# Graph LSTM in passes of two steps: row copies shared by SyncE and ScalarE, the rounded h made by VectorE

## The chip, the cores and the metric

One core of a Trainium2 chip. The metric is the device time of one execution in microseconds. The kernel before takes 1952.23 us, the median of 3 runs (1951.27 to 1952.39).

## What is computed

6250 nodes have a feature row of 128 numbers and 32 neighbours each (200,000 edges). The rows are normalised and passed through a relu; each node's 32 neighbour rows then go through an LSTM of width 128, one neighbour a step, and the last h is projected and added to the node's own row.

```python
h = jnp.maximum(_layernorm(x, axis=-1), 0.0)
seq = h[col].reshape(n, deg, d)
def step(carry, x_t):
    h, c = carry
    gates = x_t @ w_ih.T + h @ w_hh.T + b
    i, f, g, o = jnp.split(gates, 4, axis=-1)
    c = jax.nn.sigmoid(f) * c + jax.nn.sigmoid(i) * jnp.tanh(g)
    h = jax.nn.sigmoid(o) * jnp.tanh(c)
    return ((h, c), None)
out = x + h_last @ w_lin.T + b_lin
```

## The kernel before, in words

First the kernel computes `x_t @ w_ih.T` once for every node and stores it as a table in HBM, one row of 512 numbers (2 KB) a node. From then on a step only fetches table rows and adds `h @ w_hh.T`.

**Units.** The nodes are 48 full tiles of 128 and a tail of 106. Four tiles make a group of 512 columns, so a step has 12 full units and, in its middle (slot 6 of 13), the tail. The order is fixed: step after step, the same groups in each. Step 0 is separate ("raw" units, from the features themselves). All engines run the units in the same order; `k` counts the units of a pass, and a pass (the body of a hardware loop, `passes`, L275) is 4 steps, 52 units. Passes 0 and 7 are written out, 1 to 6 are the loop.

**Getting rows (POOL, L462).** For each full unit POOL issues four indirect gathers, each of 128 rows, into one of 8 slots; a slot is free when PE has used it (`rows_used`). In one unit of a pass, `COPIED_UNIT` (the first unit of its last step), the fourth tile isn't gathered: SP copies it.

**Copies (SP).** SP reads row addresses into registers, up to 16 at once (L353), and issues one DMA for each row (L357): 106 rows of the tail in every step (`copy_tail`) and 32 of the 128 rows of the copied tile (`copy_rows`). It also loads each step's indexes for POOL into `step_idx`, four buffers deep, behind a wait for `rows_used` (L392).

**PE (gate_sums, L575).** A unit has four PSUM banks (forget, input, output, candidate), and units alternate between two sets. For each gate PE transposes the fetched rows into the bank (L597) and adds three products of h and the weights, each split into a rounded high and a low part (L609 to L611): hi x hi, hi x lo of h, lo x hi. It needs the bank free: for the output bank that is `h_lo_ready` of two units before (L571).

**ACT (activations, L754).** For unit k: output gate (L737), tanh of the new cell (L747), then for unit k+1 the tanh of the candidate (L718) and the forget gate (L724), then `round_h` of k, which writes h_hi, h rounded to the matmul format, from the output bank (L751), then the input gate of k+1 (L728). The three gates show as L712.

**DVE (updates, L1046).** For unit k: input part (L1000), new cell (L1015), new h into the output bank (L1029), forget gate x cell of k+1 (L1008), then `low_h`: h_lo = h - h_hi (L1034). In step 1 `add_b_lin` (L929) follows, which adds a bias to 512 columns.

The last step isn't split and has no h_hi and h_lo; each unit's h is projected and added to x instead (L1042).

Of the kernel before, what the change touches and what calls it, by code (L numbers as in the profile page):

```python
# [13 lines left out]
P = 128  # L14
# [3 lines left out]
STEPS = 4  # L18
COPIED_COLUMN = 3
# [10 lines left out]
class Schedule:  # L30
# [22 lines left out]
    def last_step(self, i, k):  # L53
        return isinstance(i, int) and i == self.passes - 1 and k >= self.body - self.width
# [4 lines left out]
    def full(self, i, k):  # L59

        return (STEPS * self.full_width * i + self.full_width * (k // self.width)
                + sum(g != self.tail_group for g in self.groups[:k % self.width]))
# [16 lines left out]
def lstm_gnn(nc, x, steps, tail_steps, w_ih_t, w_hh_t, b_ih, b_hh, w_lin_t, b_lin, out):  # L79
# [7 lines left out]
    assert tail > 0 and full_tiles == 48 and n_steps % STEPS == 0 and n_steps >= 3 * STEPS  # L87
# [12 lines left out]
    COPIED_UNIT = (STEPS - 1) * sched.width  # L100
    assert sched.group(COPIED_UNIT) * TPG + COPIED_TILE == COPIED_COLUMN
    assert STEPS * BIG % SLOTS == 0 and STEPS % 2 == 0
# [5 lines left out]
    n_starts = n_steps + sched.passes  # L108
    tail_starts = nc.dram_tensor("tail_starts", (n_starts, P), I32, kind="Internal").ap()

    with ExitStack() as ctx:
# [62 lines left out]
        step_idx = sb("step_idx", [P, STEPS, n_tiles], I32)  # L174
# [33 lines left out]
        idx_loaded = [sem(f"idx_loaded{s}") for s in range(STEPS)]  # L208
# [36 lines left out]
        copied_landed = sem("copied_landed")  # L245
# [19 lines left out]
        out_stored = sem("out_stored")  # L265

# [21 lines left out]

        def tail_copies(i, s):

            return STEPS // 2 * i + (s + 1) // 2
# [15 lines left out]
        def _(sp):  # L307
# [37 lines left out]
            table_bytes = table.bitcast(U8).rearrange("(a n) b -> a (n b)", a=1)  # L345
# [4 lines left out]

            def copy_some(starts_of, dst_of, r0, r1, landed):

                _, starts = nc.values_load_multi_w_load_instructions(  # L353
                    starts_of(r0, r1), engines=[mybir.EngineType.SP], min_val=0, max_val=(n_nodes - 1) * ROW,
                    skip_runtime_bounds_check_because="the DMA itself checks the address of the row")
                for r, start in zip(range(r0, r1), starts):
                    sp.dma_start(dst_of(r).bitcast(U8), table_bytes[:, bass.ds(start, ROW)]).then_inc(landed, 16)  # L357

            def copy_rows(i, s):
# [7 lines left out]
                for r0 in range(COPIED_ROWS * s, COPIED_ROWS * (s + 1), LOADED):  # L367
                    copy_some(lambda a, b: copied_starts[:, a:b], lambda r: copied_rows[r:r + 1, :],
                              r0, r0 + LOADED, copied_landed)

            def copy_tail(i, s):

                t, buf = STEPS * i + s, s % 2
                if not (isinstance(i, int) and t == n_steps - 1):
                    load_starts(t + 1, 1 - buf)
                sp.wait_ge(row_starts_loaded[buf], 16 * tail_copies(i, s))
# [4 lines left out]
                for r0 in range(0, tail, LOADED):  # L381
                    copy_some(lambda a, b: row_starts[:, buf, a:b], lambda r: tail_rows[r:r + 1, buf, :],
                              r0, min(r0 + LOADED, tail), tail_landed[buf])
# [32 lines left out]
        def _(pool):  # L416
# [16 lines left out]
            def gather(i):  # L433
                for k in range(sched.body):
# [8 lines left out]
                    if sched.is_tail(k):  # L443

                        pool.indirect_dma_start(
                            tail_rows[:, s % 2, :], None, table,
# [24 lines left out]
        def _(pe):  # L471
# [92 lines left out]
            def output_bank_free(i, k):  # L564
# [3 lines left out]
                if sched.last_step(*past):  # L568
                    pe.wait_ge(out_ready, past[1] - (sched.body - sched.width) + 1)
# [5 lines left out]
            def gate_sums(i):  # L575
                for k in range(sched.body):
# [15 lines left out]
                    def rows_in(q):  # L592
                        tiles = ([(tail_rows[0:tail, s % 2, :], tail)] if is_tail
# [20 lines left out]
                    if is_tail:  # L614
                        if first_step:
                            pe.wait_ge(first_tail_landed, 16)
                        else:
                            pe.wait_ge(tail_landed[s % 2], 16 * tail * tail_copies(i, s))
                    else:

                        tiles_a_pass = TPG * (STEPS * BIG // SLOTS)
# [6 lines left out]
                        if is_copied(i, k):  # L628
                            pe.wait_ge(copied_landed, 16 * P * i)
# [33 lines left out]
        def _(act):  # L663
# [89 lines left out]

            def activations(i):  # L754
# [3 lines left out]
                for k in range(sched.body):  # L758
                    activate_output(i, k)
                    tanh_cell(i, k)  # L760
# [14 lines left out]
                    if is_split(i, k):  # L775
# [8 lines left out]
        def _(dve):  # L784
# [252 lines left out]
            def add_projection(k):  # L1037
                g = sched.group(k)
                dve.wait_ge(projected, k - (sched.body - sched.width) + 1)
# [6 lines left out]
            def updates(i):  # L1046
# [3 lines left out]
                for k in range(sched.body):  # L1050
# [4 lines left out]
                    if past and sched.last_step(*past):  # L1055
                        if past[1] == sched.body - sched.width:
# [15 lines left out]
                    if first_pass and k // sched.width == 1:  # L1072
# [46 lines left out]
```

## Time and profile before

| | |
|---|---|
| median of 3 runs | 1952.23 us |
| the profiled execution | 1951.41 us |
| its span, first to last instruction | 1949.6 us |
| mean granted clock of PE | 0.997 |
| POOL, gathers of rows (L462) | 1481, 946 ns each |
| SP, row copies: tail / copied tile | 3286 / 896 |
| ACT, roundings (L751) | 372, 597 ns each |

The profile is of one execution. Its span is 1.8 us shorter than that execution's time. "Busy" counts compute instructions, and for POOL the issuing of gathers; the queues of DMA issues appear as SPq and ACTq. "Idle before" is the time that an engine stood still ahead of an instruction, with what ended it ("issue": nothing that the profile shows).

### The profile page before, as it was taken

The page shows a single profiled execution, that of the slowest core. Times are in us where ns is not written, and L with a number is a line of the kernel's source. Part 1 is how long each engine was busy: PE and PEld are TensorE (multiplying, and loading weights), DVE is VectorE, ACT ScalarE, POOL GpSimd, SP SyncE. Part 2 cuts the span into 40 slices and gives each one's busy share as a digit, 9 for nine tenths or more (in the row PEclk, how much of TensorE's full clock was granted, in tenths as well). Part 3 has the DMA queues.
Part 4 walks back from the last instruction along what each step waited for, and adds up shares of the span by engine and source line. Part 5 has one row for each costly group of instructions (what it writes and reads, how often), then busy time and mean ns, then how long its engine had stood idle before and what let it go on. Part 6 is the DMA issues. An engine that isn't in the chain of part 4 may idle for free.

```text
span 1949.6 us, 42370 instructions
## 1 busy us (share of the span) xinstructions
PE 1873.7 (96%) x11166; PEld 1545.6 (79%) x11166; DVE 1355.2 (70%) x2382; ACT 1412.0 (72%) x2565; POOL 1448.2 (74%) x1536
## 2 busy tenths in 40 slices
PE   8999999999999999999999999999999999999998
PEld 3478888888888887888878788787887878878787
DVE  8877667677676776666767666666666666666665
ACT  5876777777677777777767777677776777777775
POOL 6777777777777777777777777777777777777774
PEclk9999999999999999999999999999999999999999
DMA  9777677777777777777777777777777777777776
GB/s 294 233 208 214 204 216 217 217 216 216 218 217 217 217 216 218 216 217 216 216 218 217 217 217 215 218 216 216 217 216 217 216 216 217 216 217 215 217 223 177
DMA packets 153809, 424.05 MB, mean 218 GB/s; under 512 B 34463, under 2 KB 47210, under 8 KB 153538
## 3 DMA queue, kind: packets, MB, share of 16 engines
q0 software_dynamic: 120096, 391.74, 67.4%
q1 hardware_dynamic: 33292, 29.02, 4.8%
q8 instruction: 98, 1.61, 0.3%
q14 instruction: 173, 1.42, 0.2%
q10 hardware_dynamic: 150, 0.27, 0.1%
HBM read 404.85 MB, written 16.07 MB: 216 GB/s over the span
## 4 chain that ended last, share of the span: by engine, by line
POOL 31%; DVE 21%; issue 20%; ACT 13%; PE 12%; DMA 1%; DVEq 0%; POOLq 0%; ACTq 0%; SPq 0%
POOL rows L462 31%; DVE cell L1015 6%; ACT cell L718 6%; DVE input_part L1000 6%; DVE h_lo L1034 6%; ACT ps L712 5%; PE ps L597 4%; PE ps L609 2%; PE ps L610 2%; PE ps L611 2%; DVE ps L1008 2%; PE ps L486 1%; ACT tanh_c L747 1%; DMA gate_table<-rows 1%; DVE ps L1029 1%
## 5 line engine op out<-in xcount | busy, mean ns | idle before, releaser
L462 POOL DMA_INDIRECT rows<-gate_table,step_idx x1481 | 1400.8, 946 | 456.5 <-issue 444.0
L597 PE MATMUL ps<-ident,rows 128*128 128x128 f32 x5924 | 788.5, 274 | 44.8 <-DMA rows<-gate_table,step_idx 25.0
L597 PEld LDWEIGHTS ps<-ident,rows 128*128 128x128 f32 x5924 | 685.9, 141 | 175.6 <-issue 44.6
L712 ACT ACTIVATE ps<-ps,bias_cols 128x512 f32<-128x512 f32 (+1 forms) x1235 | 757.6, 637 | 46.4 <-PE ps L611 27.4
L609 PE MATMUL ps<-h_hi,w_hh_hi 128*128 128x512 f32 x1488 | 652.6, 439 | 0.0
L611 PE MATMUL ps<-h_hi,w_hh_lo 128*128 128x512 f32 x1488 | 588.8, 396 | 0.0
L610 PE MATMUL ps<-h_lo,w_hh_hi 128*128 128x512 f32 x1488 | 587.9, 395 | 0.0
L747 ACT ACTIVATE tanh_c<-cell 128x512 f32<-128x512 f32 (+1 forms) x416 | 252.1, 606 | 445.1 <-DVE cell L1015 441.4
L1029 DVE TENSOR_TENSOR ps<-ps,tanh_c 128x512 f32<-128x512 f32 x372 | 260.2, 700 | 276.8 <-ACT tanh_c L747 276.7
L1008 DVE TENSOR_TENSOR ps<-ps,cell 128x512 f32<-128x512 f32 (+1 forms) x403 | 268.5, 666 | 188.6 <-ACT ps L712 188.6
L611 PEld LDWEIGHTS ps<-h_hi,w_hh_lo 128*128 128x128 f32 x1488 | 280.0, 188 | 68.8
L610 PEld LDWEIGHTS ps<-h_lo,w_hh_hi 128*128 128x128 f32 x1488 | 283.0, 190 | 34.6
L609 PEld LDWEIGHTS ps<-h_hi,w_hh_hi 128*128 128x128 f32 x1488 | 281.9, 189 | 34.9
L1015 DVE TENSOR_TENSOR cell<-ps,input_part 128x512 f32<-128x512 f32 (+1 forms) x403 | 265.8, 660 | 44.5 <-DVE input_part L1000 3.2
L1000 DVE TENSOR_TENSOR input_part<-ps,cell 128x512 f32<-128x512 f32 (+1 forms) x403 | 262.1, 650 | 36.3 <-ACT ps L712 19.3
L718 ACT ACTIVATE cell<-ps,bias_cols 128x512 f32<-128x512 f32 (+1 forms) x416 | 268.8, 646 | 9.6 <-PE ps L611 8.9
L1034 DVE TENSOR_TENSOR h_lo<-ps,h_hi 128x512 fp32r<-128x512 f32 x372 | 253.5, 682 | 14.7 <-ACT h_hi L751 14.7
L751 ACT ACTIVATE h_hi<-ps 128x512 fp32r<-128x512 f32 x372 | 222.2, 597 | 9.5 <-DVE ps L1029 9.5
L425 POOL DMA_INDIRECT rows<-x,step_idx x48 | 45.7, 953 | 18.6 <-issue 14.3
L486 PE MATMUL ps<-w_ih_sb,feat 128*128 128x512 f32 (+1 forms) x98 | 51.4, 631 | 0.2 <-ACT feat L673 0.2
L597 PE MATMUL ps<-ident,tail_rows 106*128 106x106 f32 x127 | 26.2, 263 | 15.4 <-DVE h_lo L1034 14.8
L605 PE MATMUL ps<-h_tail,w_hh_sb 128*128 128x106 f32 x248 | 38.1, 277 | 0.0
(65 smaller groups left out, 374.7 us busy)
## 6 DMA issues: line engine op xcount, KB each, us to landing
tail_rows<-gate_table SPq DMA_DIRECT2D x3286, 2.0 KB
rows<-gate_table,step_idx POOLq DMA_INDIRECT x1481, 3.8
first_feat<-gate_table SPq DMA_DIRECT2D x896, 2.0 KB
gate_table<-rows SPq DMA_DIRECT2D x49, 256.0 KB
out<-x_sb SPq DMA_DIRECT2D x12, 256.0 KB
x_sb<-x SPq DMA_DIRECT2D x3, 768.0 KB, 10.0
step_idx<-steps SPq DMA_DIRECT2D x32, 24.5 KB, 3.3
rows<-x,step_idx POOLq DMA_INDIRECT x48, 3.5
```

Of the source, the lines that this page charges most:

```text
L462: pool.indirect_dma_start(rows[:, slot, j, :], None, table, bass.IndirectOffsetOnAxis(ap=step_idx[:, s, g * TPG + j:g * TPG + j + 1].bitca ...
L597: last = nc.tensor.matmul(ps[:, base + q, j * P:j * P + m], src[:, q * hid:(q + 1) * hid], ident[0:m, 0:m], start=(j == 0), stop=first_ste ...
L609: nc.tensor.matmul(acc, hi, h_hi[:, g, 0:n], start=False, stop=False, skip_group_check=True)
L610: nc.tensor.matmul(acc, hi, h_lo[:, g, 0:n], start=False, stop=False, skip_group_check=True)
L611: return nc.tensor.matmul(acc, lo, h_hi[:, g, 0:n], start=False, stop=True, skip_group_check=True)
L712: return nc.scalar.activation(bank, bank, ACT.Sigmoid, bias=bias_cols[:, q:q + 1])
L718: nc.scalar.activation(cell[:, GROUPS + k % 2, 0:n], ps[:, 4 * (k % 2) + CAND, 0:n], ACT.Tanh, bias=bias_cols[:, CAND:CAND + 1]).then_inc( ...
L1000: product = nc.vector.tensor_tensor(input_part[:, buf, 0:n], gate, cand, ALU.mult)
L1008: nc.vector.tensor_tensor(gate, gate, cell[:, g, 0:n], ALU.mult).then_inc(forget_part_done, 1)
L1015: nc.vector.tensor_tensor(cell[:, g, 0:n], ps[:, 4 * buf + FORGET, 0:n], input_part[:, buf, 0:n], ALU.add).then_inc(cell_ready, 1)
L1029: nc.vector.tensor_tensor(dst, gate, tanh_c[:, buf, 0:n], ALU.mult).then_inc(h_computed, 1)
L1034: nc.vector.tensor_tensor(h_lo[:, g, :], ps[:, 4 * (k % 2) + OUTPUT, :], h_hi[:, g, :].bitcast(F32), ALU.subtract).then_inc(h_lo_ready, 1)
```

## The change

A pass has two steps (26 units) in place of four; passes 1 to 14 are the loop. One tile of every pass is copied: tile 11, the last of unit 15, that is, of the third unit of the second step. SP copies 64 of its rows, 32 in each step; ACT copies the other 64, between its output gate and its tanh of the cell, either reading up to 16 addresses or issuing four DMAs in a unit: rows 64 to 91 of the next pass's tile in the units behind 15, the other 36 of the pass's own in the units ahead of it. `step_idx` is two buffers deep, so SP's wait for `rows_used` is for the step before the last. Before SP loads the next addresses it waits until ACT has read its share. From step 1 on `round_h` isn't called on ACT; in `low_h` DVE makes h_hi itself by a `tensor_copy` from the output bank, ahead of the subtraction, which waits for it. The roundings of step 0 stay on ACT.

```diff
-STEPS = 4
-COPIED_COLUMN = 3
+COPIED_COLUMN = 11
...
-        self.body = STEPS * self.width
-        self.passes = n_steps // STEPS
+        self.body = 2 * self.width
+        self.passes = n_steps // 2
...
-    COPIED_TILE = TPG - 1
-    COPIED_ROWS = P // STEPS
+    COPIED_UNIT, COPIED_TILE = 15, TPG - 1
+    SP_ROWS = P // 2
...
-        step_idx = sb("step_idx", [P, STEPS, n_tiles], I32)
+        step_idx = sb("step_idx", [P, 2, n_tiles], I32)
...
             def copy_rows(i, s):
 
                 if s == 0:
...
-                for r0 in range(COPIED_ROWS * s, COPIED_ROWS * (s + 1), LOADED):
-                    copy_some(lambda a, b: copied_starts[:, a:b], lambda r: copied_rows[r:r + 1, :],
-                              r0, r0 + LOADED, copied_landed)
+                half = SP_ROWS // 2
+                for r0 in range(half * s, half * (s + 1), LOADED):
+                    _, starts = nc.values_load_multi_w_load_instructions(
+                        copied_starts[:, r0:r0 + LOADED], engines=[mybir.EngineType.SP],
+                        min_val=0, max_val=(n_nodes - 1) * ROW,
+                        skip_runtime_bounds_check_because="the DMA itself checks the address of the row")
+                    for r, start in enumerate(starts, r0):
+                        sp.dma_start(copied_rows[r:r + 1, :].bitcast(U8), table_bytes[:, bass.ds(start, ROW)]
+                                     ).then_inc(copied_by_sp, 16)
 
...
             def copy_tail(i, s):
 
-                t, buf = STEPS * i + s, s % 2
+                t = 2 * i + s
                 if not (isinstance(i, int) and t == n_steps - 1):
-                    load_starts(t + 1, 1 - buf)
-                sp.wait_ge(row_starts_loaded[buf], 16 * tail_copies(i, s))
+                    load_starts(t + 1, 1 - s)
+                sp.wait_ge(row_starts_loaded[s], 16 * (i + s))
                 sp.sem_inc(tails_cleared, 1)
 
                 wait_from_one(sp, tail_used, t - 1)
                 sp.sem_inc(tails_cleared, 1)
...
             def load_steps(i):
-                for s in range(STEPS):
-                    first = isinstance(i, int) and i == 0
-                    if first and s == 0:
+                for s in range(2):
+                    if isinstance(i, int) and i == 0 and s == 0:
                         continue
-                    if not first:
-
-                        sp.wait_ge(rows_used, sched.full(i, sched.width * s) - (STEPS - 1) * sched.full_width)
-                    if not (first and s == 1):
-                        sp.dma_start(step_idx[:, s, :], steps[bass.ds(STEPS * i + s, 1), :, :].rearrange("a p n -> p (a n)")
+
+                    wait_from_one(sp, rows_used, sched.full(i, sched.width * s) - sched.full_width)
+                    if isinstance(i, int) and 2 * i + s == 2:
+                        wait_from_one(sp, tail_used, 1)
+                    if not (isinstance(i, int) and i == 0):
+                        sp.dma_start(step_idx[:, s, :], steps[bass.ds(2 * i + s, 1), :, :].rearrange("a p n -> p (a n)")
                                      ).then_inc(idx_loaded[s], 16)
                     copy_tail(i, s)
-                    if not first:
+                    if not (isinstance(i, int) and i == 0):
                         copy_rows(i, s)
-                if not (isinstance(i, int) and i == sched.passes - 1):
+                if isinstance(i, int) and i == 0:
+                    load_copied_starts(1)
+                elif not isinstance(i, int):
+
+                    sp.wait_ge(act_starts_read, i)
+                    sp.sem_inc(tails_cleared, 1)
                     load_copied_starts(i + 1)
...
                         if is_copied(i, k):
-                            pe.wait_ge(copied_landed, 16 * P * i)
+                            pe.wait_ge(copied_by_sp, 16 * SP_ROWS * i)
+                            pe.wait_ge(copied_by_act, 16 * (P - SP_ROWS) * i)
...
+            copy_units = [k for k in range(sched.body) if not sched.is_tail(k) and k != COPIED_UNIT]
+            copy_work, r0 = {}, SP_ROWS
+            for units, blocks in (([k for k in copy_units if k > COPIED_UNIT], (16, 12)),
+                                  ([k for k in copy_units if k < COPIED_UNIT], (16, 16, 4))):
+                for block in blocks:
+                    copy_work[units.pop(0)] = ("read", r0, r0 + block)
+                    for r in range(r0, r0 + block, TPG):
+                        copy_work[units.pop(0)] = ("issue", r, r + TPG)
+                    r0 += block
+            assert r0 == P
...
+            def copy_rows(i, k):
+                after = k > COPIED_UNIT
+                if k not in copy_work or (isinstance(i, int) and (i == 0 and not after or i == sched.passes - 1 and after)):
+                    return
+                what, r0, r1 = copy_work[k]
+                if what == "read":
+                    if r0 == SP_ROWS:
+                        act.wait_ge(copied_starts_loaded, 16 * (i + 1))
+                        act.sem_inc(copies_cleared, 1)
+
+                        act.wait_ge(rows_used, sched.full(i, COPIED_UNIT) + 1)
+                        act.sem_inc(copies_cleared, 1)
+                    _, starts = nc.values_load_multi_w_load_instructions(
+                        copied_starts[:, r0:r1], engines=[mybir.EngineType.Activation],
+                        min_val=0, max_val=(n_nodes - 1) * ROW,
+                        skip_runtime_bounds_check_because="the DMA itself checks the address of the row")
+                    starts_read.update(zip(range(r0, r1), starts))
+                    if r1 == P:
+                        act.sem_inc(act_starts_read, 1)
+                    return
+                for r in range(r0, r1):
+                    act.dma_start(copied_rows[r:r + 1, :].bitcast(U8), table_bytes[:, bass.ds(starts_read[r], ROW)]
+                                  ).then_inc(copied_by_act, 16)
+
             def activations(i):
                 if isinstance(i, int) and i == 0:
                     activate_cand(0, 0)
                     activate_input(0, 0)
                 for k in range(sched.body):
                     activate_output(i, k)
+                    copy_rows(i, k)
                     tanh_cell(i, k)
                     following = sched.following(i, k)
...
-                    if is_split(i, k):
+
+                    if is_split(i, k) and sched.first_step(i, k):
                         round_h(i, k)
...
             def low_h(i, k):
                 g = sched.group(k)
+                if not sched.first_step(i, k):
+                    dve.wait_ge(h_computed, sched.unit(i, k) + 1)
+                    nc.vector.tensor_copy(h_hi[:, g, :], ps[:, 4 * (k % 2) + OUTPUT, :]).then_inc(h_hi_ready, 1)
                 dve.wait_ge(h_hi_ready, sched.full(i, k) + 1)
                 nc.vector.tensor_tensor(h_lo[:, g, :], ps[:, 4 * (k % 2) + OUTPUT, :], h_hi[:, g, :].bitcast(F32),
                                         ALU.subtract).then_inc(h_lo_ready, 1)
```


## Rows read from the trace of the kernel before

**Rows 1.** The page, part 1: busy time, share of the span and instructions, by engine

```profile
PE 1873.7 (96%) x11166; PEld 1545.6 (79%) x11166; DVE 1355.2 (70%) x2382; ACT 1412.0 (72%) x2565; POOL 1448.2 (74%) x1536
```

**Rows 2.** Groups of instructions, POOL, 225 to 1930 us: busy, mean ns; idle before

```profile
L462 POOL DMA_INDIRECT rows<-gate_table,step_idx x1362 | 1287.8, 946 | 415.2 <-issue 409.1 <-PE ps L597 6.1
```

**Rows 3.** Timeline of ACT, one unit from 999.9 us: start, duration, instruction, idle before

```profile
999.88 0.63 ACT L747 ACTIVATE tanh_c<-cell 128x512 f32<-128x512 f32 x1 [1.17 <-DVE cell L1015]
1000.41 0.67 ACT L718 ACTIVATE cell<-ps,bias_cols 128x512 f32<-128x512 f32 x1
1000.98 0.65 ACT L712 ACTIVATE ps<-ps,bias_cols 128x512 f32<-128x512 f32 x1
1001.55 0.60 ACT L751 ACTIVATE h_hi<-ps 128x512 fp32r<-128x512 f32 x1
1002.03 1.25 ACT L712 ACTIVATE ps<-ps,bias_cols 128x512 f32<-128x512 f32 x2
1004.44 0.63 ACT L747 ACTIVATE tanh_c<-cell 128x512 f32<-128x512 f32 x1 [1.17 <-DVE cell L1015]
```

**Rows 4.** Timeline of DVE, the same unit

```profile
1001.67 0.70 DVE L1008 TENSOR_TENSOR ps<-ps,cell 128x512 f32<-128x512 f32 x1 [0.43 <-ACT ps L712]
1002.28 0.68 DVE L1034 TENSOR_TENSOR h_lo<-ps,h_hi 128x512 fp32r<-128x512 f32 x1
1002.87 0.68 DVE L1000 TENSOR_TENSOR input_part<-ps,cell 128x512 f32<-128x512 f32 x1
1003.66 0.69 DVE L1015 TENSOR_TENSOR cell<-ps,input_part 128x512 f32<-128x512 f32 x1
```

**Rows 5.** The chain of waits, pieces one, two and four steps apart: start, duration, what

```profile
318.77 1.14 ACT ps L712 x2
...
433.60 1.13 ACT ps L712 x2
...
551.84 1.14 ACT ps L712 x2
```

**Rows 6.** Timeline of DVE in step 1, where one more operation follows h_lo

```profile
125.43 0.68 DVE L929 TENSOR_TENSOR x_sb<-x_sb,b_lin_all 128x512 f32<-128x512 f32 x1
126.03 0.68 DVE L1000 TENSOR_TENSOR input_part<-ps,cell 128x512 f32<-128x512 f32 x1
```

**Rows 7.** Timeline of ACT in step 1, the same unit

```profile
127.60 0.63 ACT L747 ACTIVATE tanh_c<-cell 128x512 f32<-128x512 f32 x1 [1.77 <-DVE cell L1015]
```

**Rows 8.** Lines 879 and 884: duration in ns (min/median/max), first and last start

```profile
L879 DVE TENSOR_SCALAR first_feat<-ps x12: 657/680/683, 60.8 to 102.3; 128x512 f32<-128x512 f32 x12
...
L884 DVE CAST w_hh_hi<-w_hh_sb x1: 501/501/501, 48.1 to 48.1; 128x512 fp32r<-128x512 f32 x1
```

**Rows 9.** Timeline of DVE around a tail unit

```profile
1014.85 0.27 DVE L1008 TENSOR_TENSOR ps<-ps,cell 128x106 f32<-128x106 f32 x1
1015.61 0.69 DVE L1034 TENSOR_TENSOR h_lo<-ps,h_hi 128x512 fp32r<-128x512 f32 x1 [0.49 <-ACT h_hi L751]
```

**Rows 10.** Timeline of SP's queue, one step

```profile
978.59 0.36 SPq L394 DMA_DIRECT2D step_idx<-steps  x1
...
1025.15 11.57 SPq L357 DMA_DIRECT2D first_feat<-gate_table  x32
1036.98 0.37 SPq L394 DMA_DIRECT2D step_idx<-steps  x1
```

**Rows 11.** Line 353, SP's reads of addresses: duration in ns (min/median/max)

```profile
L353 SPq TENSOR_LOAD <-copied_starts x56: 1135/1237/1415, 249.9 to 1855.4; - x56
```

**Rows 12.** Waits: us in total, times, longest; "issue" is no releaser seen

```profile
DVE input_part L1000 <- issue: 16.1, 5, 3.7
...
ACT ps L712 <- issue: 13.2, 5, 3.2
```

**Rows 13.** Timeline of ACT: first tanh of the cell in step 16 and in step 31

```profile
990.74 0.63 ACT L747 ACTIVATE tanh_c<-cell 128x512 f32<-128x512 f32 x1 [1.51 <-DVE cell L1015]
...
1882.54 0.64 ACT L747 ACTIVATE tanh_c<-cell 128x512 f32<-128x512 f32 x1 [1.17 <-DVE cell L1015]
```

More of the change, by code:

```diff
@@ L53, in last_step @@
     def last_step(self, i, k):
-        return isinstance(i, int) and i == self.passes - 1 and k >= self.body - self.width
+        return isinstance(i, int) and i == self.passes - 1 and k >= self.width
     def unit(self, i, k):
@@ L86, in lstm_gnn @@
     tail = n_nodes - full_tiles * P
-    assert tail > 0 and full_tiles == 48 and n_steps % STEPS == 0 and n_steps >= 3 * STEPS
+    assert tail > 0 and full_tiles == 48 and n_steps % 2 == 0 and n_steps >= 6
     TPG = 4
@@ L207, in lstm_gnn @@
         biases_loaded = sem("biases_loaded")
-        idx_loaded = [sem(f"idx_loaded{s}") for s in range(STEPS)]
+        idx_loaded = [sem(f"idx_loaded{s}") for s in range(2)]
         ones_set = sem("ones_set")
@@ L349, in load_copied_starts @@
                              ).then_inc(copied_starts_loaded, 16)
[L351 to L357, printed above, removed]
             def copy_rows(i, s):
@@ L385, in load_steps @@
+                    for r, start in zip(range(r0, r1), starts):
+                        sp.dma_start(tail_rows[r:r + 1, s, :].bitcast(U8), table_bytes[:, bass.ds(start, ROW)]
+                                     ).then_inc(tail_landed[s], 16)
             def load_steps(i):
-                for s in range(STEPS):
-                    first = isinstance(i, int) and i == 0
-                    if first and s == 0:
+                for s in range(2):
+                    if isinstance(i, int) and i == 0 and s == 0:
@@ L568, in output_bank_free @@
                 if sched.last_step(*past):
-                    pe.wait_ge(out_ready, past[1] - (sched.body - sched.width) + 1)
+                    pe.wait_ge(out_ready, past[1] - sched.width + 1)
                 elif is_split(*past):
@@ L592, in rows_in @@
                     def rows_in(q):
-                        tiles = ([(tail_rows[0:tail, s % 2, :], tail)] if is_tail
+                        tiles = ([(tail_rows[0:tail, s, :], tail)] if is_tail
                                  else [(copied_rows if is_copied(i, k) and j == COPIED_TILE else rows[:, slot, j, :],
@@ L752, in round_h @@
                                      ).then_inc(h_hi_ready, 1)
+            copy_units = [k for k in range(sched.body) if not sched.is_tail(k) and k != COPIED_UNIT]
[8 more added lines that the diff above has]
+            assert r0 == P
+            starts_read = {}
+            def copy_rows(i, k):
[9 more added lines that the diff above has]
+                        act.sem_inc(copies_cleared, 1)
+                    _, starts = nc.values_load_multi_w_load_instructions(
+                        copied_starts[:, r0:r1], engines=[mybir.EngineType.Activation],
+                        min_val=0, max_val=(n_nodes - 1) * ROW,
+                        skip_runtime_bounds_check_because="the DMA itself checks the address of the row")
+                    starts_read.update(zip(range(r0, r1), starts))
[5 more added lines that the diff above has]
+                                  ).then_inc(copied_by_act, 16)
             def activations(i):
@@ L1038, in add_projection @@
                 g = sched.group(k)
-                dve.wait_ge(projected, k - (sched.body - sched.width) + 1)
+                dve.wait_ge(projected, k - sched.width + 1)
                 tiles = slice(g * TPG, g * TPG + TPG) if g < BIG else slice(full_tiles, n_tiles)
@@ L1055, in updates @@
                     if past and sched.last_step(*past):
-                        if past[1] == sched.body - sched.width:
+                        if past[1] == sched.width:
                             dve.wait_ge(residual_ready, GROUPS)
@@ L1071, in updates @@
                         low_h(i, k)
-                    if first_pass and k // sched.width == 1:
+                    if first_pass and k >= sched.width:
                         add_b_lin(sched.group(k))
@@ L1103 @@
         "steps": steps,
-        "tail_steps": np.concatenate([steps[:, :, -1], steps[STEPS - 1::STEPS, :, COPIED_COLUMN]]),
+        "tail_steps": np.concatenate([steps[:, :, -1], steps[1::2, :, COPIED_COLUMN]]),
         "w_ih_t": np.ascontiguousarray(reorder(L0_gnn_w_ih).T),
```

28 lines of the change are left out of this document (14 added, 14 removed).

## The prediction, made before the changed kernel ran

> **What bounds the kernel now.** I read the page's busy shares first [rows 1]: they say little, since PE shows 96% but POOL, DVE and ACT each show over 70%. So I went on to the groups of instructions on POOL. From 225 us to 1930 us POOL issues 1362 gathers and does nothing else: (1287.8 + 415.2) / 1362 = 1.25 us each, and its waits for a free slot are 6.1 us in all [rows 2]. A step takes 47.75 gathers on average, 59.7 us. POOL therefore sets the end.
>
> Close behind it runs a second limit, which decides this case. The timelines of ACT and DVE over one full unit, k to k+1, are to be read as one ring [rows 3, 4]: tanh of k on ACT (999.88), tanh of the next candidate (1000.41), forget gate (1000.98); that lets DVE go on with forget x cell (1001.67), then h_lo of k (1002.28), input part (1002.87), new cell (1003.66), and that releases the next tanh on ACT (1004.44). Nothing of PE stands in the ring, every link starts within 0.1 us of the end of the one before or overlaps it, and one turn is 4.56 us. ACT's rounding of h (1001.55) is not in the ring: it lies beside forget x cell, and ACT then still idles 1.17 us for the new cell. A step of twelve such units and a tail is 57.4 us in the chain of waits: (433.60 - 318.77) / 2 [rows 5]. While POOL's head start of eight slots lasts, the ring sets the pace, after that POOL does; the two differ by only 59.7 - 57.4 = 2.3 us a step.
>
> **The change, part by part.**
>
> *One more gather in two steps is replaced.* Eight fewer in the whole program (15 copied tiles, not 7): 8 x 1.25 = 10 us off POOL [rows 2], worth something only while POOL is the bound.
>
> *The rounding moves from ACT to DVE, into the ring.* In `low_h` the copy stands between forget x cell of k+1 and h_lo of k, both in DVE's queue, and h_lo reads its result. What an extra DVE operation at this place costs, the trace shows: in step 1 `add_b_lin` runs right behind h_lo, 125.43 to the next start at 126.03, 0.60 us [rows 6], and ACT's wait for the cell grows from 1.17 to 1.77 us [rows 3, 7], the same 0.60: the ring pays all of it. For the copy itself the nearest rows are a one-input operation that reads PSUM, relu at 680 ns, and the same cast from SBUF, 501 ns [rows 8]. It reads PSUM, so I take 0.68 us. Then h_lo waits for it: where an operation reads the result of the one before (input part to new cell), start to start is 1003.66 - 1002.87 = 0.79 us; where it doesn't, 1002.28 - 1001.67 = 0.61 us [rows 4]. So the copy adds 0.79 us to the ring, between bounds of 0.61 (cast as short as from SBUF, or nothing for reading the result) and 0.79; I take 0.79, because duration (0.68) and dependence are both those of that pair. The Trainium skill, VectorE: DVE Perf Modes, section "The DRAIN you can't avoid", says that copies with a semaphore after each one take as long as without, that is, that the dependence costs nothing extra. By that rule this term would be 0.61 and the sum the first rival's; the rows here show 0.18 us more for a read of the result.
>
> Twelve units a step have the copy. Eleven pay 0.79. The one ahead of the tail pays less: its h_lo waits today 0.49 us for ACT's rounding [rows 9], after a forget x cell of 0.27 us; the copy would start some 0.2 us into that operation and put h_lo at about 1015.84 where 1015.61 stands, 0.23 us later. A step: 57.4 + 11 x 0.79 + 0.23 = 66.3 us, 8.9 more.
>
> *ACT loses the rounding and gains row copies.* Losing it is worth nothing, as ACT idles anyway. Issues stand between the output gate and the tanh: four DMAs in each of 16 units of a pass, or one read of up to 16 starts in each of 5. On SP, 32 such rows with one read in them take 11.57 us [rows 10] and a read 1.24 us [rows 11]: (11.57 - 1.24) / 31 = 0.33 us a row, 1.33 us for four. The gap that hides them grows to 1.17 + 0.48 (rounding start to input gate start [rows 3]) + 0.79 = 2.44 us. Taken at nothing; if ACT issued at over 0.61 us a row, the rest would be on the ring (a rival). The last four rows go out just ahead of the tanh of unit 12. PE cannot read them in unit 15 before it has filled the output bank of unit 14, which waits for h_lo of unit 12, over 3 us after that tanh; landing is cover enough.
>
> *SP.* It does 106 + 32 rows a step as before, 1036.98 - 978.59 = 58.4 us [rows 10], but no longer runs ahead freely: with two index buffers it starts step t when PE has finished step t-2, and it waits once a pass for ACT's last read, in unit 11. At 66.3 us a step it has 8 us to spare, and indexes and tail land in the step ahead of their use. At nothing; at POOL's pace of 59.4 us that cover would be gone.
>
> *Passes of two steps.* At a jump back DVE sits idle with nothing to wait for, 16.1 us in 5 jumps, up to 3.7 us; ACT 13.2 us beside it [rows 12]. By the chain, a pass is 551.84 - 318.77 = 233.07 us [rows 5], that is 4 x 57.4 + 3.4. Jumps go from 5 to 13. Cost of one in the new kernel: between 0 and 3.4 + 2.6 (ACT's stall behind DVE's, not beside it); I take 3.4, since every jump shown cost about that. The Trainium skill, Runtime: NRT & Kernel Launch, section "Instruction fetch mechanics", says that a taken branch stalls unless its target lies in the two pages held; a body half as long might lie there. The rows agree that long bodies stall; none shows this engine jump in a short one.
>
> **Sum.** Step 16 begins (its first tanh) at 990.74 us, and the last step at 1882.54 of a span of 1949.6 [rows 13]. Steps 1 to 15 cost 15 x 8.9 = 134 more, with 7 jumps in place of 3, 13.6: 1138. Steps 16 to 30 at 66.3, no longer held by POOL, with 6 jumps: 995 + 20 = 1015, 2153. The last step has no rounding: 67, 2220. The execution's time is 1.8 us above its span (1951.41), and the median of the runs 0.8 above that: 2222.
>
> **Rivals.**
>
> *The copy costs only 0.61.* For: the cast of 501 ns [rows 8]; against: the pair at 0.79 [rows 4]. Eleven units save 0.18 and the tail's neighbour about as much, 2.2 us a step, 65 in 30: 2157.
>
> *The shorter body does not stall at the jump.* For: it is half as long. Against: DVE and ACT stall at all five jumps [rows 12]. 13 x 3.4 = 44 less: 2178. With both of these together, 2113.
>
> *ACT's issues spill into the ring.* From 0.61 us a row on. At twice SP's price, 4 x 0.67 = 2.66 against 2.44, 0.22 us in 16 units of 15 passes, 53 us: 2275. For: two engines issue at once; against: SP's even pace.
>
> *The copy hides and POOL stays the bound: faster.* DVE idles 0.43 us a unit ahead of forget x cell [rows 4]; if the copy found room there, the ring would stay at 57.4 + 1.7 for half a jump, under POOL's 59.4, and the 10 us would show: 1942. It decides if the copy adds under 0.02 us a unit to the ring. Against: that stretch lies ahead of the copy in DVE's queue, and `add_b_lin` at the same place hid nothing. That the change didn't move the rounding at all would also end here, or, with SP at (2 x 58.4 + 3.4) / 2 = 60.1 us a step, at no change, 1952.
>
> **Chances.** Forecast 0.62; copy at 0.61, 0.12 (both savings together in it, 0.03); no stall at jumps 0.13; spill 0.07; faster 0.04; no change 0.02. The range runs from the first rival with a little of the second, 2150, to 13 stalls of 2.6 us more, 2260; outside lie the last three cases and both savings, 0.16. A measurement tells about 0.2%, 4 us, from no change: faster 0.04, same 0.02, slower 0.94.
>
> **What would show it.** A ring of 5.35 us: tanh to tanh on ACT, its wait for the cell near 1 us after the issues, the cast on DVE at 0.68 with 0.79 to h_lo; POOL idle for slots by PE in most units; 13 idle stretches of DVE with no releaser, some 3.5 us each; SP waiting for rows_used each step. I am wrong if POOL still runs without gaps, if a unit stays near 4.6 us, or if PE waits for the copied rows.

## The result and the profile after

The changed kernel takes 2152.14 us (median of 4 runs, 2151.68 to 2156.00), the kernel before 1951.97 us on the same chip. The ratio is 1.1031, with a 95% interval of 1.1018 to 1.1044: 10.3% slower. The forecast was 2222 us, 70 too many. The profiled execution took 2156.0 us.

The page of the changed kernel, from its first line, part 1 and part 3:

```profile
span 2153.8 us, 45402 instructions
...
PE 1933.6 (90%) x11166; PEld 1582.1 (73%) x11166; DVE 1596.5 (74%) x2742; ACT 1216.1 (56%) x2205; POOL 1441.0 (67%) x1528
...
q14 instruction: 120, 0.98, 0.2%
q8 instruction: 16, 0.26, 0.0%
```

Against [rows 1], DVE has 360 instructions more and ACT 360 fewer: the roundings moved. POOL is still busy for about 1440 us, now of a longer span. The two "instruction" queues bring program code (packets, MB, share); they matter below.

One unit of ACT's timeline (start, duration, instruction, idle before), then the waits (total, times, longest):

```profile
1013.23 0.63 ACT L755 ACTIVATE tanh_c<-cell 128x512 f32<-128x512 f32 x1 [1.75 <-DVE cell L1063]
1013.77 0.67 ACT L726 ACTIVATE cell<-ps,bias_cols 128x512 f32<-128x512 f32 x1
1014.34 1.23 ACT L720 ACTIVATE ps<-ps,bias_cols 128x512 f32<-128x512 f32 x2
1015.43 0.23 ACTq L797 DMA_DIRECT2D first_feat<-gate_table  x1
1015.48 0.66 ACT L720 ACTIVATE ps<-ps,bias_cols 128x512 f32<-128x512 f32 x1
1015.75 0.86 ACTq L797 DMA_DIRECT2D first_feat<-gate_table  x3
1018.52 0.63 ACT L755 ACTIVATE tanh_c<-cell 128x512 f32<-128x512 f32 x1 [2.38 <-DVE cell L1063]
```

```profile
ACT tanh_c L755 <- DVE cell L1063: 876.9, 403, 3.0
...
POOL rows L469 <- PE ps L604: 201.2, 97, 7.2
...
ACT ps L720 <- PE ps L618: 23.5, 42, 1.2
```

From tanh to tanh a unit now takes 1018.52 - 1013.23 = 5.29 us, where it took 4.56 [rows 3]. ACT waits 2.38 us for the new cell, where it waited 1.17. The four row DMAs go out beside the input gate and at the start of that wait: the first at 1015.43, the last done at 1016.61, while the new cell ends at 1018.42. And POOL, which in the stretch of [rows 2] waited 6.1 us in all for a free slot, now waits 167.4 us in that stretch and 201.2 us in the whole span: the ring sets the end.

DVE over the same unit:

```profile
1015.02 0.70 DVE L1056 TENSOR_TENSOR ps<-ps,cell 128x512 f32<-128x512 f32 x1 [0.42 <-ACT ps L720]
1015.63 0.68 DVE L1083 CAST h_hi<-ps 128x512 fp32r<-128x512 f32 x1
1016.34 0.69 DVE L1085 TENSOR_TENSOR h_lo<-ps,h_hi 128x512 fp32r<-128x512 f32 x1
1016.95 0.68 DVE L1048 TENSOR_TENSOR input_part<-ps,cell 128x512 f32<-128x512 f32 x1
1017.73 0.69 DVE L1063 TENSOR_TENSOR cell<-ps,input_part 128x512 f32<-128x512 f32 x1
```

Set beside [rows 4], the copy is one more link: it starts 0.61 us after forget x cell, as h_lo did, and h_lo comes 0.71 us behind it, not 0.79. The other links are as they were; input part to new cell is still 0.78. The two idle stretches of DVE ahead of its waits on ACT, 0.42 and 0.76 us a unit, are as long as before: none of the copy found room there.

Two more readings. From the first tanh of one step to that of the next, an undisturbed step is 57.23 us before (291.71 to 348.94) and 65.32 after (843.15 to 908.48), 8.1 more: 11 x 0.72 + 0.13 for the tail. And the waits of the changed kernel hold no row over 0.4 us in which DVE or the gates of ACT idle with no releaser, which were 16.1 and 13.2 us in five jumps [rows 12]: neither engine of the ring stalls at the 13 jumps back of the new loop. (SP, outside the ring, still does: 3.5 us lie between its last issue of a pass, at 1155.84, and the first of the next, at 1159.31.) The code queues fit this: q8 fell from 98 packets to 16, q14 from 173 to 120, with more jumps.

### The profile page after: what moved, and what is told of

Its sections match the earlier page's. It is cut to its first block, busy times and chain, and to the rows that moved or that the text cites. A ratio compares the mean times of both kernels' runs of the same rounds, so it can differ in the third digit from the quotient of the medians.

```text
span 2153.8 us, 45402 instructions
## 1 busy us (share of the span) xinstructions
PE 1933.6 (90%) x11166; PEld 1582.1 (73%) x11166; DVE 1596.5 (74%) x2742; ACT 1216.1 (56%) x2205; POOL 1441.0 (67%) x1528
## 4 chain that ended last, share of the span: by engine, by line
DVE 39%; issue 27%; ACT 18%; PE 8%; ACTq 6%; DMA 1%; DVEq 0%; SPq 0%
DVE cell L1063 12%; DVE input_part L1048 11%; DVE h_hi L1083 11%; ACT ps L720 9%; ACT cell L726 7%; ACTq L797 4%; PE ps L604 2%; DVE h_lo L1085 2%; DVE ps L1056 2%; ACTq L788 2%; ACT tanh_c L755 2%; PE ps L616 1%; PE ps L617 1%; PE ps L493 1%; PE ps L618 1%
## 5 line engine op out<-in xcount | busy, mean ns | idle before, releaser
L604 PE MATMUL ps<-ident,rows 128*128 128x128 f32 x5892 | 838.7, 279 | 123.3 <-DVE h_lo L1085 120.9
L604 PEld LDWEIGHTS ps<-ident,rows 128*128 128x128 f32 x5892 | 700.8, 143 | 278.3 <-DVE h_lo L1085 174.8
L720 ACT ACTIVATE ps<-ps,bias_cols 128x512 f32<-128x512 f32 (+1 forms) x1235 | 722.7, 634 | 26.5 <-PE ps L618 23.5
L616 PE MATMUL ps<-h_hi,w_hh_hi 128*128 128x512 f32 x1488 | 660.4, 444 | 0.0
L617 PEld LDWEIGHTS ps<-h_lo,w_hh_hi 128*128 128x128 f32 x1488 | 288.0, 194 | 33.0
L616 PEld LDWEIGHTS ps<-h_hi,w_hh_hi 128*128 128x128 f32 x1488 | 287.6, 193 | 33.6
L1083 DVE CAST h_hi<-ps 128x512 fp32r<-128x512 f32 x360 | 245.0, 681 | 0.0
L604 PEld LDWEIGHTS ps<-ident,tail_rows 106*128 106x128 f32 x127 | 18.8, 148 | 89.6 <-DVE h_lo L1085 84.6
```

The lines of the kernel that those rows point to most:

```text
L604: last = nc.tensor.matmul(ps[:, base + q, j * P:j * P + m], src[:, q * hid:(q + 1) * hid], ident[0:m, 0:m], start=(j == 0), stop=first_ste ...
L616: nc.tensor.matmul(acc, hi, h_hi[:, g, 0:n], start=False, stop=False, skip_group_check=True)
L617: nc.tensor.matmul(acc, hi, h_lo[:, g, 0:n], start=False, stop=False, skip_group_check=True)
L720: return nc.scalar.activation(bank, bank, ACT.Sigmoid, bias=bias_cols[:, q:q + 1])
L1083: nc.vector.tensor_copy(h_hi[:, g, :], ps[:, 4 * (k % 2) + OUTPUT, :]).then_inc(h_hi_ready, 1)
```

## The experiments

The theory: the copy on DVE is the whole loss, through the ring, at its place in DVE's queue. The rivals: the shorter passes or ACT's copies do part of it; a unit is longer for another reason than the copy. Then two sizes to settle, the jumps' and the copy's.

**1. The change without the rounding's move.**

```diff
-                    if is_split(i, k) and sched.first_step(i, k):
+                    if is_split(i, k):
                         round_h(i, k)
...
-                if not sched.first_step(i, k):
-                    dve.wait_ge(h_computed, sched.unit(i, k) + 1)
-                    nc.vector.tensor_copy(...)
```

> The changed kernel with the rounding of h back on ScalarE; passes of two steps and shared copies stay. Theory (the copy inside the ACT-DVE ring is the whole loss): a unit falls from 5.29 us to about 4.57, a step to 57.2 us plus what ACT's issues spill into the 1.17 us gap; then POOL (47.5 gathers x 1.25 = 59.4 us a step) or SP (58.4 us and half a jump) sets the pace: 1940 to 1980 us. Rival (ACT's issues and SP's shorter lead carry a good part of the loss): a step stays above 61 us and the time above 2010 us.

Measured: 1983.82 us, ratio 1.0167 [1.0150, 1.0184], 4 us above the range expected; the unit is back at 4.57:

```profile
1215.67 0.63 ACT L755 ACTIVATE tanh_c<-cell 128x512 f32<-128x512 f32 x1 [0.95 <-DVE cell L1063]
...
1220.24 0.63 ACT L755 ACTIVATE tanh_c<-cell 128x512 f32<-128x512 f32 x1 [0.98 <-DVE cell L1063]
```

So 168 of the 200 us lost go with the move. But it stays 32 us above the kernel before, and two rows of its waits, which the changed kernel lacks, say where:

```profile
PE ps L604 <- DMA first_feat<-gate_table: 41.0, 13, 4.8
...
ACT ps L720 <- issue: 28.0, 13, 2.5
```

PE waits once a pass for the copied rows, and ACT stalls at each of the 13 jumps. SP's queue over one pass, by its index loads:

```profile
1141.54 0.36 SPq L396 DMA_DIRECT2D step_idx<-steps  x1
...
1204.12 0.36 SPq L396 DMA_DIRECT2D step_idx<-steps  x1
...
1262.60 0.36 SPq L396 DMA_DIRECT2D step_idx<-steps  x1
```

A pass of SP takes 121.06 us, more than POOL's two steps (95 x 1.25 = 118.8); 4.2 us of it lie between its last issue of the pass, at 1199.94, and the next index load, where SP stalls at its own jump. With the ring fast again, SP is the bound, which edit 9 tests: at a step of 65 us its time was hidden, as the prediction said, and at 60 the cover is gone.

**2. The rounding's move alone**, in the kernel before with its passes of four steps: the reverse of edit 1.

> The kernel before, passes of four steps and copies by SP alone, with only the rounding moved to VectorE. Theory: a unit of 5.29 us as in the changed kernel, a step of 65.3 us, and stalls of about 3.4 us at each of the 5 jumps back, visible as idle time of VectorE without a releaser; no issues on ACT, so about 10 us less for those: 2152 - 10 + 17 = 2159 us. Rival (the body's length has nothing to do with the stalls, they vanish because the ring has become slower): no stalls at the jumps and 2142 us. Rival (issues on ACT are a good part of the loss): clearly under 2120 us.

Measured: 2171.17 us, ratio 1.1128 [1.1109, 1.1146], unit 5.29. The move alone loses more than the whole change. The difference is the jumps, which stall here; DVE at one of them:

```profile
578.51 0.69 DVE L1037 TENSOR_TENSOR h_lo<-ps,h_hi 128x512 fp32r<-128x512 f32 x1
582.17 0.69 DVE L1000 TENSOR_TENSOR input_part<-ps,cell 128x512 f32<-128x512 f32 x1 [2.97 <-issue]
```

Five jumps cost some 3 us each, about 16 of the 19 us between this kernel and the changed one. In passes of four steps DVE stalls at a jump with or without the copy; in passes of two it doesn't. So it wasn't the slower ring that made its stalls vanish.

**3. The copy at another place**: right behind the new h, ahead of forget x cell, where DVE waits for ACT.

```diff
                     new_h(i, k)
+                    if is_split(i, k) and not sched.first_step(i, k):
+                        high_h(i, k)
```

> The changed kernel with VectorE's rounding placed right behind new_h, ahead of forget x cell of the next unit, where VectorE idles 0.43 us. Theory (only the part of the copy that lies in the ring costs): new_h to copy 0.73, copy to forget x cell 0.61, so forget x cell starts 0.20 us later than in the kernel before and a unit is 4.77 us, a step about 59.5; then POOL or SP is level with the ring: 1955 to 1995 us. Rival (one more operation on VectorE costs its whole time wherever it stands, or VectorE's load counts): a unit of 5.2 to 5.3 us and 2120 to 2155 us.

Measured: 1988.68 us, ratio 1.0188 [1.0171, 1.0205]; unit 4.77.

```profile
1012.18 0.70 DVE L1077 TENSOR_TENSOR ps<-ps,tanh_c 128x512 f32<-128x512 f32 x1 [0.76 <-ACT tanh_c L755]
1012.92 0.69 DVE L1082 CAST h_hi<-ps 128x512 fp32r<-128x512 f32 x1
1013.52 0.69 DVE L1056 TENSOR_TENSOR ps<-ps,cell 128x512 f32<-128x512 f32 x1
1014.12 0.68 DVE L1087 TENSOR_TENSOR h_lo<-ps,h_hi 128x512 fp32r<-128x512 f32 x1
```

The same instruction, as long, costs the ring 0.20 us a unit here and 0.72 in the change: from new h to forget x cell it is 1.34 us, where 1015.02 - 1013.89 = 1.13 had to pass for ACT's forget gate anyway. So most of the 10% is the place in the queue and not the work. The ring is still 0.20 us a unit longer than with ACT's rounding, but the times of edits 1 and 3 overlap (1983.0 to 1989.4 and 1985.5 to 1991.5 us): neither is shown to be the faster.

**4. No tile copied**: all 48 gathers on POOL in every step, no row copies by SP or ACT; the rounding stays on DVE.

> The changed kernel without the copied tile: POOL gathers all 48 tiles of a step (60.0 us of 65.4), SP copies only the tail, ACT issues nothing. Theory (ACT's issues cost only what steps over 65.32 us show, 0.34 us a step): 2152 - 10 = 2142 us, all steps 65.32 us. Rival (ACT's queue is on the path, as its 6% of the chain of waits suggests): up to 6% less, 2020 to 2110 us.

Measured: 2155.99 us, ratio 1.1050 [1.1032, 1.1069]. A miss: ACT issues nothing now and the time is no lower. The copies on ACT cost the ring nothing, and the rival of a spill falls. Steps 2 to 30 of the changed kernel are 65.56 us in the mean and not 65.32 (now and then 66.58), and 65.49 here, so ACT's issues are not the reason. The timeline shows where the rest lies: in the unit behind the tail, 3.63 us when undisturbed and 3.86 in the mean. In the steps of 66.58 a gate of ACT waits 1.2 us for PE there, the longest of the waits for PE shown above. Why PE is late at that place stays open.

**5. The copy made by another operation**: adding a tile of zeros in place of the cast, to see whether the 0.71 belongs to the kind of operation.

> The changed kernel with VectorE's copy replaced by the addition of a tile of zeros, two inputs in place of one, same result. The copy to h_lo is 0.71 us from start to start, input part to new cell 0.78, both with the reading of the result. Theory (an operation with two inputs lets its reader start 0.07 us later): addition to h_lo 0.78 us, a unit of 5.36 us, 24 us more, 2170 to 2185 us. Rival (the place in the program decides, or what the reader reads): unit 5.29 us, 2150 to 2158 us.

Measured: 2157.09 us in a single run. DVE:

```profile
1015.42 0.68 DVE L1087 TENSOR_TENSOR h_hi<-ps,zeros 128x512 fp32r<-128x512 f32 x1
1016.13 0.69 DVE L1092 TENSOR_TENSOR h_lo<-ps,h_hi 128x512 fp32r<-128x512 f32 x1
1016.74 0.68 DVE L1052 TENSOR_TENSOR input_part<-ps,cell 128x512 f32<-128x512 f32 x1
1017.53 0.69 DVE L1067 TENSOR_TENSOR cell<-ps,input_part 128x512 f32<-128x512 f32 x1
```

Still 0.71, and 0.79 in the pair below. The kind doesn't matter; the theory behind this run falls.

**6. A second wait at h_lo.** What the pair has and the copy lacks is a second wait. An added wait for `input_summed` at h_lo was to show it.

> The changed kernel with a second semaphore wait on h_lo (for the input sums of the next unit, there in time by then). In the changed kernel the copy to h_lo is 0.71 us from start to start, input part to new cell 0.78, with equal durations; the new cell waits for two semaphores, h_lo for one. Theory (the second wait is the 0.07 us that the prediction took for the price of reading the result): copy to h_lo 0.78 to 0.79 us, a unit of 5.36 us, 29 steps x 11 or 12 x 0.07 = 24 us more, about 2176 us. Rival (the difference lies in what is read, the new cell reads PSUM and SBUF written by others): no change, 2150 to 2157 us.

Measured: 2153.80 us, ratio 1.1038 [1.1021, 1.1055], no change. The added wait ended up on a register instruction ahead of the cast and not at h_lo, so this run tells nothing for or against.

**7. The two waits of the new cell, the other way round.**

```diff
-                dve.wait_ge(forget_part_done, sched.recurrent(i, k) + 1)
                 dve.wait_ge(input_part_done, sched.unit(i, k) + 1)
+                dve.wait_ge(forget_part_done, sched.recurrent(i, k) + 1)
```

> The changed kernel with the two waits of the new cell in the other order in the code. In its trace the wait for VectorE's own result of just before (input part) is an instruction of its own, 0.04 us after that result, and the new cell starts 0.06 us after it; where the wait is on the operation itself (copy to h_lo) the start comes 0.03 us after the result. In the run with two waits on h_lo the second wait had landed on a register instruction ahead of the copy, so it tested nothing. Theory (the 0.07 us is that separate instruction): now the wait for forget x cell, long over, is the separate one; input part to new cell falls to 0.71 us, a unit to 5.22, a step by 13 x 0.07 = 0.9 us, the whole by 27 us: about 2125 us. Rival (the 0.07 us belongs to the operations): 2150 to 2156 us.

Measured: 2134.68 us, ratio 1.0943 [1.0926, 1.0960]; unit 5.22.

```profile
1011.24 0.68 DVE L1048 TENSOR_TENSOR input_part<-ps,cell 128x512 f32<-128x512 f32 x1
1011.95 0.69 DVE L1063 TENSOR_TENSOR cell<-ps,input_part 128x512 f32<-128x512 f32 x1
```

Now this pair, too, is at 0.71, and 17 us are gone by the order of two lines. Here the new cell's operation carries one of its two waits, the one written first; the other one is an instruction of its own. In the changed kernel line 1062 is the wait for the input part, and its view shows:

```profile
L1062 DVEq EVENT_SEMAPHORE  x403: 21/21/21, 112.0 to 2146.9; - x135
```

As the code stands, that instruction holds the wait that ends last, for the input part. Swapped, it holds the wait for forget x cell, which ended long ago. So the 0.79 that the prediction took from [rows 4] is 0.61 for a next operation that needs nothing of the one before, 0.10 for waiting for its result and reading it (no run parts the two), and 0.07 to 0.08 for a late wait that stands by itself. The copy pays the first two. The run gained less than the 27 us expected: steps 2 to 30 fell by 0.70 us in the traces (65.56 to 64.86) and not by 0.9, in part because the unit behind the tail, where ACT waits for PE, grew from 3.86 to 3.95 us in the mean.

The Trainium skill, VectorE: DVE Perf Modes, section "The DRAIN you can't avoid", says that a semaphore after each copy costs nothing extra. Where the next operation waits for the result and reads it, the rows here show 0.10 us more (0.71 against 0.61), and 0.13 from new h to the copy in edit 3 (0.74); the prediction put that at 0.18.

**8. Rounding on ACT, ACT padded, and no copies: what decides the stall at the jump.** Two kernels. The first is the change with one tiny activation a unit added on ACT, into a column that nothing reads, where ACT has room:

```diff
                     copy_rows(i, k)
+                    nc.scalar.activation(pad[:, k:k + 1], bias_cols[:, 0:1], ACT.Sigmoid)
```

> The changed kernel with one tiny activation more in every unit on ScalarE (one column, result unused): ACT's loop body grows from 360 to 386 executed instructions, the ring stays as it is. Theory (length decides): ACT's code is fetched again in every pass, the small instruction packets rise from 120 to about 180, and ACT shows idle time without a releaser at 13 jumps unless its gap of 2.4 us a unit swallows it; time 2150 to 2185 us. Rival (length does not decide, the stalls go with the rounding on ACT): packets stay near 120 and nothing else changes.

The second is edit 1 together with edit 4:

> Passes of two steps, rounding on ScalarE, no tile copied (POOL gathers all 48, SP copies the tail alone): ACT's loop body is 247 executed instructions, against 376 and 385 in the two runs that stalled at the jumps and 360 in the changed kernel, which did not. Theory (a body of up to some 360 is kept, a longer one is fetched anew at each jump): no idle time of ACT without a releaser at the jumps, last unit of a pass 4.57 us. Rival (the stall comes from the rounding, which waits for new h just ahead of the jump): stalls of about 2 us at 13 jumps as before. POOL sets the time either way, 48 x 1.25 = 60 us a step: 1955 to 1975 us.

Measured, a single run each: 2152.1 us for the first, where ACT's stalls are back, and 1960.2 us for the second, where ACT has none. The padded kernel's waits and code queue:

```profile
ACT ps L721 <- issue: 15.8, 13, 1.9
```

```profile
q14 instruction: 186, 1.52, 0.2%
```

66 packets more than in the changed kernel, 5 a jump, by 26 short instructions in ACT's loop alone. The time is unchanged, since ACT has 2.4 us of room a unit. Counted in the trace over one pass, ACT executes 360 instructions in the changed kernel and 248 without copies, with no stall; with 376 and 417 (edit 9), 385 (edit 1), 386 (here), 431 (edit 2) and 480 (before) it stalls at every jump. So the length of the body decides and not the rounding or the pace, and in these kernels ACT's limit lies between 360 and 376 executed instructions. Where the body starts in the code moved along with its length (by 12 instructions from 360 to 376), and no run moves that alone, so the limit may hold for these positions only. For DVE the runs give only that 243 jump freely and 423 don't. The Trainium skill, Runtime: NRT & Kernel Launch, section "Instruction fetch mechanics", says that a taken branch stalls unless its target lies in the window of pages held; the trace agrees, in that short bodies jump freely and long ones bring their code again at each pass.

**9. Rounding on ACT, with the copies shared otherwise.** Edit 1 showed two costs besides: SP's pass and ACT's stalls. Giving SP more rows (68) makes ACT's body shorter; giving it fewer (48) relieves SP. The edit for the second:

```diff
-    SP_ROWS = P // 2
+    SP_ROWS = 48
...
-                    for r in range(r0, r0 + block, TPG):
-                        copy_work[units.pop(0)] = ("issue", r, r + TPG)
-                    r0 += block
+                    for n in (6, 5, 5):
+                        copy_work[units.pop(0)] = ("issue", r0, r0 + n)
+                        r0 += n
```

> Rounding back on ScalarE, passes of two steps, ACT copies 60 rows (four reads and issues less), SP 68: ACT's loop body falls from 385 to about 376 executed instructions. With the rounding on ACT at 385 ACT stalled 2.2 us at each of 13 jumps, in the changed kernel at 360 it did not. Theory (what counts is that the engine's own loop body is short enough, the bound lying between 360 and 385, perhaps at 384, three fetches of 128): no idle time of ACT without a releaser at the jumps, the last unit of a pass at 4.57 us as the others. Rival (the stall comes from the faster pace, or from the rounding standing at the loop's end): stalls of about 2 us at 13 jumps remain. The time is slower than with 64 rows, since SP has more to do: 1985 to 2045 us.

> Rounding back on ScalarE, passes of two steps, and ACT copies 80 of the 128 rows (16 in three units, 6, 5 and 5), SP 48. Theory (with the rounding on ACT it was SP that set the pace, 2 x 58.4 + 3.5 = 120.3 us a pass, and PE's waits for copied rows in unit 15 are SP being late; ACT's issues run ahead of its engine and cost nothing): SP falls by 16 x 0.33 = 5.3 us to 115 a pass, the ring with one stall at the jump is 2 x 57.25 + 1.8 = 116.3, POOL 95 x 1.25 = 118.8 sets the pace; last gather about 10 us earlier than in the kernel before: 1938 to 1950 us, no waits of PE for copied rows. Rival (six issues in a unit spill into the ring): units of over 4.7 us and more than 1955 us.

Measured: with 60 rows on ACT 2092.84 us (a single run), with 80 rows 1942.98 us, ratio 0.9955 [0.9942, 0.9969]. The waits of the first, then the gathers of the second over the stretch of [rows 2]:

```profile
PE ps L604 <- DMA first_feat<-gate_table: 127.4, 14, 10.6
...
ACT ps L720 <- issue: 28.4, 13, 2.4
```

```profile
L469 POOL DMA_INDIRECT rows<-gate_table,step_idx x1354 | 1280.2, 945 | 412.9 <-issue 401.6 <-PE ps L604 11.3
```

The first missed on both counts: ACT stalls still (its 376 instructions), and SP, with four more rows a pass and a third read in each step, took 127.3 us over a pass (index loads at 1136.53 and 1263.80), so PE waits 9 us a pass. SP's pass grew by 6.2 us over edit 1. Four rows at 0.33 us [rows 10, 11] and two reads of two addresses at 0.73 are 2.8 of it; two of the four reads of 16 take 3.5 us in place of 1.2, 4.6 more, and the stall at SP's jump is 1.0 shorter: 6.4 together. Why those two reads take so long stays open. In the second, PE doesn't wait for copied rows at all, POOL runs without gaps as in [rows 2], and the 10 us that fewer gathers are worth show at last: 8.2 measured. ACT's stalls remain, 28.8 us in 13, but lie beside POOL's work, which sets the end. Five or six issues in a unit of ACT cost the ring nothing even with the rounding there: its unit is 4.57.

**10. The same with the waits of edit 7.**

> The kernel in which ACT rounds and copies 80 rows, with the two waits of the new cell swapped as well. Theory: the ring shortens by 0.07 us a unit, but POOL sets the pace there, 1473 gathers x 1.25 us without gaps, so that nothing is gained but in the last step: 1940 to 1944 us. Rival (the ring still holds POOL up in the first half and at the jumps): 1930 to 1938 us.

Measured: 1941.18 us, ratio 0.9953 [0.9940, 0.9967]. Against 1942.98 that is within what a measurement can tell: where POOL is the bound, a faster ring is worth nothing. These two are the versions that beat both kernels, the one before by 8 and 10 us, about half a per cent.

## Why the prediction came out as it did

*The mechanism.* The copy entered the ring, no idle time of DVE hid it, and POOL turned from the bound into one that waits. Edits 1 and 2 show that the move alone makes the loss, edit 3 that most of it is its place in the queue.

*The step that failed: jumps.* The prediction charged 13 jumps at 3.4 us, 44 us, because every jump in sight stalled, and gave the rival "the shorter body does not stall" 0.13. That rival is what happened: no stall at any of 13 jumps. The prediction saw that no row showed this engine jump in a short body, and then took the price of a long one. Edits 2 and 8 show that the body's length decides.

*The term that was mis-sized: the copy.* 0.72 us and not 0.79, 11 times in 30 steps, 23 us. The duration (0.68) and the place were right; the pair it was taken from carries a late wait of its own instruction, 0.07 us, which the copy has not (edit 7). The rival at 0.61 was off by more on the other side. The tail's neighbour pays 0.13 and not 0.23, 3 us in 30 steps.

*Together*: 2222 - 44 - 23 - 3 = 2152. Smaller errors cancel in this sum: the undisturbed step before was 57.23 and not 57.4, which counts in steps 16 to 30 alone, some 3 us too many; steps of the changed kernel are 0.24 us longer than undisturbed ones in the mean, some 7 us too few; and the execution in which that was read was itself 4 us above the median.

*Luck.* The forecast's path, with 13 stalls in it, is not what happened. That 2152 still lies in the range of 2150 to 2260, by 2 us, is luck: the lower end was made from another case, the copy at 0.61 with nearly every stall. That rival's 2157 is the nearest figure of all, by a mechanism that the rows refute, since the copy costs 0.72 and the stalls are gone.

*ACT's issues and SP at nothing.* Both prices held: taking the copies out gains nothing (edit 4), and SP has time to wait, 100.5 us for rows to be used (in 15 waits, not in every step) and 53.8 us for ACT's reads. But the issues hide in another way than the prediction had it: they run beside ACT's gates, so ACT's wait for the new cell is 2.38 us and not the 1 us or so that issues in ACT's own time would have left. Edit 1 is what the prediction said of SP's cover at POOL's pace; there it costs PE 41 us in waits.

*POOL's 10 us at nothing.* Held in the changed kernel (though POOL waits in 97 places, fewer than one unit in three, and not in most units), and edit 9 shows them where POOL is the bound: its 1943 is the figure that the rival "POOL stays the bound" had worked out (1942).

## What to carry to other kernels

Look for the ring before moving work to the engine with the lower busy share: here the rounding cost nothing on ACT, outside the ring, and on DVE what its place in the queue left uncovered, 0.20 us a unit at one place and 0.72 at another. When a price is taken from a pair of rows, look for what else stands between the two, above all a wait that is an instruction of its own; put the wait that ends last on the operation itself. And where a loop body is made shorter, the stall at its jump may vanish altogether and not only come more often: count the instructions of each engine before carrying over a price.

## What the runs showed that was not expected

- A wait in an instruction of its own, 21 ns long, delays the operation behind it by 0.07 us if it ends last; two swapped lines took 17 us (2152.1 to 2134.7).
- In these kernels ACT jumps freely in a body of 360 executed instructions and stalls for about 2 us in one of 376, with 5 code packets more at each jump.
- DMA issues of ACT, four to six in a unit at 0.23 us each, run beside its activations (1015.43 issue, 1015.48 gate) and cost its unit nothing.
